# Attention stage of a mixture-of-experts macaron layer: routing half a period later, Q and K read by ScalarE, squares multiplied in float16

**Trace summary.** The page is one execution under the profiler, slowest core; times in us unless marked ns, Lnnn a source line. Parts: engine busy times, 40 slices in busy tenths (PEclk is TensorE's granted clock), DMA queues, the critical chain, the costliest instruction groups (busy, mean ns, idle before and its releaser), DMA issues.

```text
span 818.0 us, 15457 instructions
## 1 busy us (share of the span) xinstructions
PE 727.4 (89%) x5695; PEld 544.5 (67%) x5695; DVE 514.0 (63%) x1174; ACT 368.7 (45%) x591; POOL 272.9 (33%) x245
## 2 busy tenths in 40 slices
PE   2457799999999999999999999987999999999993
PEld 2443588787777876466767676763687787777873
DVE  4890467767766763556668666743667767766751
ACT  3740446634743650433543354332545733744550
POOL 3377223451353343001232123224142352343232
PEclk9558799999999999999999999998999999999997
DMA  9972994342432003601220110101332331433000
GB/s 307 334 256 102 312 342 161 103 158 73 142 108 91 31 14 101 209 1 59 72 79 15 52 51 32 43 24 42 115 114 89 127 131 51 142 109 116 8 1 0
DMA packets 63657, 88.21 MB, mean 108 GB/s; under 512 B 5485, under 2 KB 56049, under 8 KB 63416
## 3 DMA queue, kind: packets, MB, share of 16 engines
q1 hardware_dynamic: 56696, 74.05, 27.6%
q0 software_dynamic: 6912, 13.51, 4.8%
HBM read 59.20 MB, written 38.04 MB: 119 GB/s over the span
## 4 chain that ended last, share of the span: by engine, by line
PE 57%; DVE 18%; issue 9%; POOL 7%; ACT 5%; DMA 3%; SPq 0%; POOLq 0%; DVEq 0%; ACTq 0%
PE ps L851 18%; PE ps L865 17%; PE ps L870 9%; PE ps L759 6%; POOL routed L526 4%; DVE w_lo L1164 3%; DVE xs L1149 2%; DVE r_st L1013 2%; DVE arena L1178 1%; PE ps L970 1%; PE ps L968 1%; ACT rows_first L731 1%; DVE arena L1276 1%; ACT r_xn_both L608 1%; ACT r_xn_both L664 1%
## 5 line engine op out<-in xcount | busy, mean ns | idle before, releaser
L664 ACT ACTIVATE arena<-ps,b_cols 128x640 f16<-128x640 f32 x128 | 101.8, 796 | 198.2 <-PE ps L851 114.9
L1178 DVE TENSOR_TENSOR arena<-r_xn_both,arena 128x640 f16<-128x640 f32 x128 | 123.4, 978 | 68.3 <-ACT r_xn_both L664 68.3
L851 PE MATMUL ps<-xT_hi,w_hi 128*128 128x320 f16 x512 | 111.3, 299 | 0.3 <-DVE xT_lo L1172 0.3
L851 PE MATMUL ps<-xT_hi,w_lo 128*128 128x320 f16 x512 | 111.3, 299 | 0.0
L851 PE MATMUL ps<-xT_lo,w_hi 128*128 128x320 f16 x512 | 111.3, 299 | 0.0
L664 ACT ACTIVATE r_xn_both<-ps,b_cols 128x640 f32<-128x640 f32 x128 | 101.2, 791 | 0.0
L865 PE MATMUL ps<-w_hi,arena 128*128 128x256 f16 x640 | 83.0, 273 | 15.6 <-DVE w_lo L1164 12.9
L551 POOL DMA_INDIRECT out_dram<-y_rows,y_idx x40 | 41.3, 1032 | 152.6 <-DVE y_rows L1193 129.5
L551 POOL DMA_INDIRECT x_rows<-y_rows,y_idx x40 | 41.1, 1028 | 153.1 <-DVE y_rows L1193 130.3
L541 POOL TENSOR_SCALAR w_hi<-w_sb 128x1024 f16<-128x1024 f32 x32 | 88.7, 2800 | 0.3
L1187 DVE SCALAR_TENSOR_TENSOR y_b<-ps,b_sb 128x256 f32<-128x256 f32 x80 | 33.9, 424 | 78.7 <-PE ps L870 78.7
(11 more groups left out here) (157 smaller groups left out, 1253.9 us busy)
## 6 DMA issues: line engine op xcount, KB each, us to landing
w_sb<-in_L_ffn_w_dram SPq DMA_DIRECT2D x32, 1024.0 KB, 6.1
routed<-filler SPq DMA_DIRECT2D x2, 5200.0 KB, 28.9
xe<-routed SPq DMA_DIRECT2D x14, 650.0 KB, 4.2
rows_first<-in_L_attn_x_dram SPq DMA_DIRECT2D x8, 512.0 KB, 8.0
out_dram<-rows SPq DMA_DIRECT2D x8, 512.0 KB, 3.1
x<-x_rows SPq DMA_DIRECT2D x7, 512.0 KB, 4.5
b_sb<-in_L_ffn_b_dram SPq DMA_DIRECT2D x1, 1024.0 KB, 14.1
xe<-routed SPq DMA_DIRECT2D x2, 390.0 KB, 3.6
```

Of the source, the lines that this page charges most:

```text
L664: nc.scalar.activation(dst.rearrange("p (a t) -> p a t", a=2), ps[:, b:b + 2, 0:HALF], ACT.Relu, scale=H_SCALE / W_SCALE, bias=b1_cols[:, ...
L851: mm = nc.tensor.matmul(ps[:, b + a, 0:HALF], w_part[:, k, m * P:(m + 1) * P], x_part[:, k, a * HALF:(a + 1) * HALF], start=(k == 0 and i ...
L1178: nc.vector.tensor_tensor(hT_lo[:, m, :], h_full[:, m % 2, :], hT_hi[:, m, :], ALU.subtract).then_inc(s_hlo, 1)
```

**Old kernel.**

| what | before |
| --- | --- |
| time, median of 3 (lowest to highest) | 815.78 us (815.73 to 815.97) |
| profiled execution, its own time | 819.71 us |
| its span in the profile | 818.0 us |
| PE busy in the span | 727.4 us (89%) |
| DVE busy | 514.0 us (63%) |
| ACT busy | 368.7 us (45%) |
| POOL busy | 272.9 us (33%) |
| PE share of the chain that ended last | 57% |

**Reference program.**

```python
def ffn(x):                                   # top-1 routing, 8 experts of 256 x 1024, capacity 640
    combine, dispatch = top1_gate(tokens, wg, capacity)
    dispatched = jnp.einsum('sec,sm->ecm', dispatch, tokens)
    h = jax.nn.relu(jnp.einsum('ecm,emf->ecf', dispatched, w1) + b1[:, None, :])
    expert_out = jnp.einsum('ecf,efm->ecm', h, w2) + b2[:, None, :]
    return jnp.einsum('sec,ecm->sm', combine, expert_out).reshape(x.shape)

def attn(x):                                  # 16 heads of 16, linear attention
    q, k, v = (split_heads(x @ W.T + b) for W, b in ((Wq, bq), (Wk, bk), (Wv, bv)))
    def feature(t):
        t = t / math.sqrt(16)
        return jnp.exp(jnp.einsum('bhnd,dm->bhnm', t, R) - 0.5 * jnp.sum(t * t, -1, keepdims=True))
    qp, kp = feature(q), feature(k)
    kv = jnp.einsum('bhnd,bhne->bhde', kp, v)
    z = 1.0 / (jnp.sum(qp, axis=-1) + 1e-8)
    return merge_heads(jnp.einsum('bhnd,bhde,bhn->bhne', qp, kv, z)) @ Wo.T + bo

x = x + 0.5 * ffn(layernorm(x))               # x: 8 x 512 x 256, float32
x = x + attn(layernorm(x))
x = x + 0.5 * ffn(layernorm(x))
```

**Patch.** The routing of a batch moves from period r+1 to the place half a period later: its transposes on TensorE, their evacuation on ScalarE and the low part on VectorE move to the start of the next period, and the choice of the expert moves behind the attention output. The transposes of the next batch's tokens move to the end of the period. Q and K leave PSUM through ScalarE (value and square, two passes over the bank) where VectorE wrote the value and ScalarE squared it. VectorE splits each square into two float16 parts, and TensorE multiplies them by a float16 matrix, eight products in place of four in float32. K's features come before Q's. On GpSimd the next batch's normalization comes before the routing's scatters. The logits and counts share PSUM banks 2 and 3 with the attention output.

```diff
-        LOGITS, COUNTS = [3, 6], [2, 7]
+        LOGITS, COUNTS = [(3, 0), (2, 3 * (P + NH))], [(2, 0), (3, 3 * (P + NH))]
...
-        QK_ORDER = [1, 2, 0, 3]
+        QK_ORDER = [2, 3, 1, 0]
...
                 hb = h - 1 if r % 2 == 0 else h
+                if r < NBAT - 1:
+                    norm_rstd(n + 1, h, r + 1)
                 if r >= 2:
                     route_scatter(NBAT + n - 2, NBAT // 2 + h - 1, NBAT + r - 2)
-                if r < NBAT - 1:
-                    norm_rstd(n + 1, h, r + 1)
                 if 1 <= r <= NBAT:
                     route_rstd(NBAT + n - 1, NBAT // 2 + hb, NBAT + r - 1)
...
+            def tokens_T_high(n, h, r):
+                act.wait_ge(s_atp, n + 1)
+                if r >= 1:
+                    act.wait_ge(s_vps, n)
+                for k in range(KD):
+                    nc.scalar.copy(a_xT_hi[:, k, :], ps[:, k, :]).then_inc(s_axhi, 1)
+
...
+            def square(n, r, i):
+                c = QK_ORDER[i]
+                act.wait_ge(s_qkps, 2 * KD * n + i + 1)
+                if i == 0 and r >= 1:
+                    act.wait_ge(s_fps, 2 * KD * n)
+                nc.scalar.activation(qk[:, c, :], ps[:, 4 + c, :], ACT.Identity, scale=QSCALE / W_SCALE,
+                                     bias=qk_bias[:, c:c + 1]).then_inc(s_qk, 1)
+                nc.scalar.activation(qk2[:, c, :], ps[:, 4 + c, :], ACT.Square, scale=QSCALE / W_SCALE,
+                                     bias=qk_bias[:, c:c + 1]).then_inc(s_qk2, 1)
...
             def attend(n, h, r):
                 early, late, placed = r < NBAT, 1 <= r <= NBAT, r >= 2
+                hn = h if r % 2 == 0 else h + 1
+                if r == 0:
+                    tokens_T_high(0, 0, 0)
+                if placed:
+                    route_evacuate(NBAT + n - 2, h, NBAT + r - 2)
                 if early:
...
+                    square(n, r, 0)
+                    square(n, r, 1)
                 if placed:
                     route_exp(NBAT + n - 2, h, NBAT + r - 2)
...
                 if early:
...
-                        nc.scalar.activation(qk2[:, c, :], qk[:, c, :], ACT.Square).then_inc(s_qk2, 1)
+                    square(n, r, 2)
+                    square(n, r, 3)
                 if r < NBAT - 1:
                     norm(n + 1, h, r + 1)
                 if early:
...
+                    for i, c in enumerate(QK_ORDER[:KD]):
+                        act.wait_ge(s_fps, 2 * KD * n + i + 1)
...
+                        nc.scalar.activation(kf[:, c - KD, :], ps[:, 4 + c, :], ACT.Exp).then_inc(s_f, 1)
                 if late:
                     route_norm(NBAT + n - 1, h, NBAT + r - 1)
                 if early:
-                    for c in range(KD):
...
+                    for i, c in enumerate(QK_ORDER[KD:]):
...
+                        nc.scalar.activation(qf[r % 2][:, c, :], ps[:, 4 + c, :], ACT.Exp).then_inc(s_f, 1)
                     act.wait_ge(s_ktps, n + 1)
...
                     nc.scalar.copy(kt[r % 2][:, :, :], tok_banks(6)).then_inc(s_kt, 1)
+                if r < NBAT - 1:
+                    tokens_T_high(n + 1, hn, r + 1)
...
                 if placed:
-                    logits(NBAT + n - 2, h, NBAT + r - 2)
...
+                    rows_T(NBAT + n - 2, h, NBAT + r - 2)
                 if late:
                     pe.wait_ge(s_kv, b + 1)
+                    pe.wait_ge(s_f, 2 * KD * (b + 1))
...
+                if early:
+                    pe.wait_ge(s_axlo, KD * (n + 1))
+                    project(n, r, 0)
+                    project(n, r, 1)
+                if late:
+                    pe.wait_ge(s_o, b + 1)
+                if placed:
+                    logits(NBAT + n - 2, h, NBAT + r - 2)
+                if early:
+                    project(n, r, 2)
+                    project(n, r, 3)
+                if r == NBAT:
+                    keep_warm(5, WARM_TAIL[0])
                 if placed:
                     counts(NBAT + n - 2, h, NBAT + r - 2)
...
                 if late:
-                    pe.wait_ge(s_o, b + 1)
...
                 if early:
+                    if placed:
+                        pe.wait_ge(s_rdl, NBAT + n - 1)
+                        pe.wait_ge(s_req, NBAT + n - 1)
+                        pe.wait_ge(s_rpm, NBAT + n - 1)
...
                 if early:
...
+                    pe.wait_ge(s_qk2, 2 * KD * (n + 1))
+                    for c in QK_ORDER:
                         nc.tensor.matmul(ps[:, 4 + c, :], r_heads[:, :], qk[:, c, :], start=True, stop=False)
-                        pe.wait_ge(s_qk2, 2 * KD * n + QK_ORDER.index(c) + 1)
-                        nc.tensor.matmul(ps[:, 4 + c, :], minus_half_head[:, :], qk2[:, c, :],
+                    for i, c in enumerate(QK_ORDER):
+                        pe.wait_ge(s_sqlo, 2 * KD * n + i + 1)
+                        nc.tensor.matmul(ps[:, 4 + c, :], minus_half_h[:, :], sq_hi[:, c, :],
+                                         start=False, stop=False)
+                        nc.tensor.matmul(ps[:, 4 + c, :], minus_half_h[:, :], sq_lo[:, c, :],
                                          start=False, stop=True).then_inc(s_fps, 1)
...
-                if late:
-                    if early:
-                        pe.wait_ge(s_f, 2 * KD * n + KD)
-                    rows_T(NBAT + b, h, NBAT + rb)
                 if early:
-                    pe.wait_ge(s_f, 2 * KD * (n + 1))
+                    pe.wait_ge(s_f, 2 * KD * n + KD)
                     for j in range(NJ):
                         for m in range(KD):
                             mm = nc.tensor.transpose(tok_banks(6)[:, j, m * P:(m + 1) * P],
                                                      kf[:, m, j * P:(j + 1) * P], ident[:, :])
                     mm.then_inc(s_ktps, 1)
+                if r < NBAT - 1:
+                    tokens_T(n + 1, hn, r + 1)
...
+            def split_square(n, i):
+                c = QK_ORDER[i]
+                dve.wait_ge(s_qk2, 2 * KD * n + i + 1)
+                nc.vector.tensor_scalar(sq_hi[:, c, :], qk2[:, c, :], SQ_MAX, None, ALU.min).then_inc(s_sqhi, 1)
+                dve.wait_ge(s_sqhi, 2 * KD * n + i + 1)
+                nc.vector.scalar_tensor_tensor(out=sq_lo[:, c, :], in0=qk2[:, c, :], scalar=SQ_MAX,
+                                               in1=sq_hi[:, c, :], op0=ALU.min,
+                                               op1=ALU.subtract).then_inc(s_sqlo, 1)
+
             def attend(n, h, r):
                 early, late, placed = r < NBAT, 1 <= r <= NBAT, r >= 2
                 b, rb = n - 1, r - 1
                 hb = h - 1 if r % 2 == 0 else h
                 hn = h if r % 2 == 0 else h + 1
+                if early:
+                    tokens_T_low(n, h, r)
                 if r < NBAT - 1:
...
                     nc.vector.tensor_tensor(kv[:, :, 0:P], ps[:, 2, 0:D].rearrange("p (m e) -> p m e", e=P),
...
-                if early:
...
                 if placed:
-                    route_choose(NBAT + n - 2, h, NBAT + r - 2)
-                    route_seen(NBAT + n - 2, h, NBAT + r - 2)
+                    route_low(NBAT + n - 2, h, NBAT + r - 2)
                 if late:
...
                     ins.then_inc(s_o, 1)
+                if early:
+                    split_square(n, 0)
+                if placed:
+                    route_choose(NBAT + n - 2, h, NBAT + r - 2)
+                    route_seen(NBAT + n - 2, h, NBAT + r - 2)
+                if early:
+                    split_square(n, 1)
+                if r < NBAT - 1:
+                    norm_shift(n + 1, hn, r + 1)
                 if placed:
                     route_place(NBAT + n - 2, h, NBAT + r - 2)
-                if early:
-                    for i, c in enumerate(QK_ORDER):
-                        dve.wait_ge(s_qkps, 2 * KD * n + i + 1)
-                        if i == 0 and r >= 1:
-                            dve.wait_ge(s_fps, 2 * KD * n)
-                        nc.vector.tensor_scalar(qk[:, c, :], ps[:, 4 + c, :], QSCALE / W_SCALE, qk_bias[:, c:c + 1],
-                                                ALU.mult, ALU.add).then_inc(s_qk, 1)
                 if late:
...
                 if early:
+                    split_square(n, 2)
...
                     nc.vector.tensor_tensor(xb[r % 2][:, :, :], x1[r % 2][:, :, :],
...
                     nc.vector.scalar_tensor_tensor(out=vt[r % 2][:, :, :], in0=tok_banks(2), scalar=1.0 / W_SCALE,
...
-                if r < NBAT - 1:
-                    norm_shift(n + 1, hn, r + 1)
+                    split_square(n, 3)
                 if late:
...
                     route_stats(NBAT + b, NBAT // 2 + hb, NBAT + rb)
                     route_shift(NBAT + b, NBAT // 2 + hb, NBAT + rb)
-                    route_low(NBAT + b, NBAT // 2 + hb, NBAT + rb)
```

(94 more changed lines are left out.)

**Outcome.** The edit cost 2.3% of the run time.

The kernel after takes 836.13 us (median of four, 830.75 to 836.69) against 815.88 us: slower by a ratio of 1.0227, 95% interval 1.0201 to 1.0253.

What follows compares the result with a forecast made beforehand. The prediction took a ring of dependences through all engines, not TensorE's work, to bound attention: periods of 29.4 us, about 2.1 longer, seven adding 14 to 15 us, the first saving about 2, giving 828 us, range 810 to 836.

Steps and rivals of the forecast that it cites:

- the ring from one batch to the next: Attention: dependences through all engines, from one batch's key-value products to the next's, as long as the 27.27 us period.
- TensorE's saving of 1.7 us a period, if the ring allows it: Square products in attention: float16 pairs for float32 save 0.43 us a bank, at most 14 us over eight periods.
- The new rows 3.2 us later: VectorE begins the new rows 20.2 us after the key-value products instead of 16.97, delayed by transposes, waiting and splits.
- that wait at 1.5 us: Ahead of the rows: wait for VectorE, doing tokens' low part and statistics before masking the key-value product, about 1.5 us.
- Behind the rows 1.1 us less: From new rows to next key-value products: only the key transposes, 1.11 us, leave the 10.30 us part of the ring.
- the forecast was 2.1: Attention period: 16.97 + 3.2 + 10.30 - 1.1 = 29.4 us, about 2.1 us longer.
- Seven periods at 14 to 15 us and a saving of 2 at the start: Attention: seven longer periods add 14 to 15 us; the first, without routing, saves about 2 us.
- the last stretch: From the eighth batch's key-value products to the second expert layer's first product; the forecast gave it no term.
- The way to a gain that was forecast: Quick splits start rows by 17 us after key-value products; ring 26.2 us, about 806 us; chance of over 0.2% faster 0.21.
- 1.1 us together as estimated: VectorE's splits of the squares: eight added passes, estimated at about 1.1 us a bank.

**Why the prediction was right in direction and short in size.**

The forecast was 828 us, 12 more than before, in a range from 810 to 836. Measured were 836.1 us, 20 more, at the upper end of that range.

**The main cause, as predicted: the ring from one batch to the next, not TensorE.** One batch's key-value products wait for the key copy on ScalarE. The copy stands in program order behind the row normalization of the routing, which hangs on the new rows (the attention output added to the tokens) of the batch before. The change lengthens that ring from 27.3 to about 29 us and makes TensorE wait 24.0 us for the key copy over the eight batches, where it waited 2.8 us before. The clock is not what lengthens the period: those at full clock are 28.9 us long too. With only the row normalization moved behind Q's exponentials, the key copy and the copies of the next tokens, and all else of the change kept, the period was 25.8 us and the kernel took 810.5 us, against 818.5 us for the kernel before on the same chip. That one position on ScalarE decides between 2.3% slower and 0.9% faster.

**TensorE's saving of 1.7 us a period, if the ring allows it: right.** With the key copy first, float16 squares gave periods of 25.8 us and float32 squares 27.4 us, 810.5 against 821.7 us on two chips (0.9908 and 1.0060 of the kernel before there). In the trace before, a float32 product of 128 x 512 took 0.86 us and a float16 one 5.19/24 = 0.22 us. The Trainium skill ("FP8 and Floating Point Precision", TensorE Precision Notes) says that a true float32 product makes four passes through the array; the two durations, four to one, agree.

**The new rows 3.2 us later: right, 3.39 us measured** (20.36 in place of 16.97 us after the key-value products, in one period of each trace; 2.7 to 3.4 us in the five in the middle). By the starts in the two traces:

- From the key-value products to the outputs it is 4.36 us in place of 2.70: the row transposes, and slower products or the wait for the mask (VectorE's masked copy of the key-value product, which the outputs read), cost 1.66 us. The forecast had that wait at 1.5 us; in the periods at full clock after the first it was 1.05 us, and where the products were slower there was none.
- The logits, now behind the outputs, bring the output's transposes another 0.7 us later.
- The rows start 1.70 us behind the last output projection in place of 0.71: VectorE is late by 0.99 us more.

With the split taken out and float32 squares put back, the period fell from 29.0 to 28.2 us although TensorE had more to do, the rows came 17.5 us after the key-value products, and the kernel took 828.0 us, so the split did stand on the ring. What wasn't named is that ScalarE's new reading of Q, which each split waits for, stands there too.

**Behind the rows 1.1 us less: 1.50 measured** (8.80 in place of 10.30 us; 1.3 us in the other periods in the middle). Together 3.39 - 1.50 = 1.89 us in this period; the forecast was 2.1.

**Seven periods at 14 to 15 us and a saving of 2 at the start: 13.6 and 2.5 measured.** Both are near, the first in part by luck: the forecast took the seven as alike, but the first costs 3.4 us and the other six 1.1 to 2.1.

**The step that failed is the last stretch, which the sum left out.** From the eighth batch's key-value products to the first product of the second expert layer it is 45.13 us in place of 40.32, 4.8 us that the forecast put at nothing. The other terms give 13.6 - 2.5 = 11.1 us, near the 12 us forecast; with this one it is the 15.9 us of the two spans.

Half of it, 2.3 us, is slower products. The outputs' sums are read 7.2 us after the key-value products start in place of 4.8. TensorE had just waited 4.1 us for the key copy, and the key-value products took 3.78 us in place of 2.05. The changed kernel, and then the same with the row normalization behind the key copy (start us, us, engine and line; in brackets the wait ahead):

```profile
549.97 3.78 PE L786 MATMUL ps<-rows_first 128*128 128x128 f32 x16 [4.12 <-ACT rows_first L756]
553.54 1.70 PE L803 MATMUL ps<-ident,r_xn_both 128*128 128x128 f32 x8
555.08 2.02 PE L957 MATMUL ps<-kv,rows_first 128*128 128x136 f32 x16
```

```profile
523.63 2.05 PE L785 MATMUL ps<-rows_first 128*128 128x128 f32 x16 [1.10 <-ACT rows_first L753]
525.51 1.04 PE L802 MATMUL ps<-ident,r_xn_both 128*128 128x128 f32 x8
526.39 2.02 PE L956 MATMUL ps<-kv,rows_first 128*128 128x136 f32 x16
```

There the sums are read 4.8 us after, as before the change, and the stretch takes 42.78 us. So the row transposes and their low part, which moved ahead of the outputs, cost nothing there by themselves; the logits had stood in that place.

The other half, 2.5 us, is moved work. There nothing is projected any more, and the logits, seven warming products (whose results nobody reads) and the counts stand between the output and its transposes, 2.65 us from one to the other where there was next to nothing.

The remaining 4 us to the medians' 20.2 come from the two profiled executions, above all that of before, which was 3.8 us above its median; where they were spent isn't shown.

**The way to a gain that was forecast didn't come about.** It wanted splits so quick that the rows start 17 us after the key-value products. The two passes of a split took 0.43 and 0.69 us a bank, 1.1 us together as estimated. A gain came another way, which the forecast did not name as one: with the splits as they are and the row normalization behind the key copy.

**What to carry to other kernels.**

In a software pipeline whose engines run in program order, a period is the longest ring of waits from one batch to the next, even with the busiest engine above 95%: follow the chain of waits once around before pricing work taken from that engine. Look in each queue on the ring for an instruction that the next batch needs but that stands behind one hanging on the last batch; moving it may cost nothing and turn a loss into the gain that was meant. Work that is moved half a period later can be on the path in full where the pipeline drains, here 2.5 us of it, so price the last period apart.

**What the runs showed of the hardware that wasn't expected.**

**VectorE's split slows GpSimd.** A power of 128 x 4 elements on GpSimd took 1.04 us with VectorE waiting and 1.49 us in the kernel whose last split stands behind the row statistics, in all seven periods: there the second pass of the split, a scalar-tensor-tensor of two SBUF inputs, ran beside it. That took back nearly half of the 1.0 us a period by which the rows came earlier; the kernel took 832.3 us where 829 was expected. The Trainium skill ("SBUF — State Buffer", Who interferes with whom) says that the two engines share a pair of SBUF ports, as an exclusive lock, and that a VectorE instruction with two SBUF inputs contends with a GpSimd one that reads SBUF. The longer power beside the split agrees; that the port is the cause was not isolated.

**The granted clock falls in some periods with the same wait, and costs little while a wait behind it takes up the loss.** TensorE waited 3.2 to 3.3 us for the key copy in the two periods shown of the changed kernel. In the one with a mean clock of 1.00 (2.4 GHz) the sixteen key-value products took 2.05 us; in the one with 0.94, a part of it at 1.2 GHz, 3.65 us. The periods were 28.91 and 29.16 us long: the slower products fill time in which TensorE would have waited for the mask. Where no such wait follows it costs in full: in the last stretch, after a wait of 4.1 us, 2.3 us. With the key copy moved first, the wait ahead of each of the seven periods was 0.2 us and the clock 1.00 in all of them.
